# Second norm of a modulated block: where scale and shift are applied, and on which layout of the rows

**Profile.** One profiled execution on the slowest core, in us unless ns is written; L12 is line 12 of the kernel. 1 busy time (PEld: TensorE's weight loads), 2 busy tenths in 40 slices (PEclk: granted clock), 3 DMA queues, 4 the chain that ended last, 5 costly groups with the idle time before them and its releaser, 6 DMA issues. The chain is left out here.

```text
span 505.7 us, 10252 instructions
## 1 busy us (share of the span) xinstructions
PE 423.4 (84%) x2694; PEld 345.0 (68%) x2694; DVE 384.7 (76%) x1003; ACT 316.9 (63%) x970; POOL 309.5 (61%) x393
## 2 busy tenths in 40 slices
PE   4489865999999999998856666999999739999992
PEld 3236443576767777776736566899999729999991
DVE  3899578799999999985458598277777617888881
ACT  1268536799999999998755111166666416666660
POOL 1046720499999999999940006777777733555443
PEclk9699876899999999999985977999999959999996
DMA  8699940000101101002103205699888649400000
GB/s 250 172 324 354 363 148 1 1 23 0 44 9 36 41 0 41 18 25 57 49 21 105 84 1 171 170 288 288 275 255 267 197 154 379 153 29 32 33 31 1
DMA packets 49861, 61.82 MB, mean 122 GB/s; under 512 B 5204, under 2 KB 37959, under 8 KB 49812
## 3 DMA queue, kind: packets, MB, share of 16 engines
q1 hardware_dynamic: 41814, 44.13, 27.7%
q0 software_dynamic: 6240, 16.14, 10.1%
q10 hardware_dynamic: 1758, 0.99, 0.7%
HBM read 36.63 MB, written 24.36 MB: 121 GB/s over the span
## 5 line engine op out<-in xcount | busy, mean ns | idle before, releaser
L1523 PE MATMUL bank<-yz,big 128*128 128x128 f32 x624 | 88.4, 287 | 5.7 <-ACT yz L658 4.2
L1523 PEld LDWEIGHTS bank<-yz,big 128*128 128x128 f32 x624 | 79.0, 198 | 10.4 <-ACT yz L658 6.5
L903 DVE SCALAR_TENSOR_TENSOR big<-bank,cwh,big 128x511 f32<-128x511 f32 (+2 forms) x96 | 71.5, 744 | 4.9 <-ACT big L492 2.7
L663 ACT ACTIVATE M4b<-bank,big 128x128 f32<-128x128 f32 x156 | 44.6, 368 | 29.8 <-PE bank L1523 29.8
L663 ACT ACTIVATE M4a<-bank,big 128x128 f32<-128x128 f32 x156 | 44.6, 369 | 29.2 <-PE bank L1523 29.2
L1228 DVE COPY big<-wall 128x644 f32 (+1 forms) x78 | 50.3, 649 | 7.3 <-issue 5.9
L1262 DVE TENSOR_TENSOR bank<-bank,big 128x128 f32<-128x128 f32 x78 | 23.3, 299 | 38.1 <-PE bank L1530 36.2
L1310 PE MATMUL bank<-hold,wzT 128*128 128x512 f32 (+1 forms) x64 | 37.8, 680 | 11.7 <-DVE big L903 11.7
L768 POOL DMA_INDIRECT xbcT<-token_rows,src_ix x17 | 18.1, 1064 | 47.8 <-DVE src_ix L1208 42.9
L1530 PE MATMUL bank<-big,M4b 128*128 128x128 f32 x312 | 41.9, 278 | 0.3 <-ACT M4b L663 0.3
L1530 PE MATMUL bank<-big,M4a 128*128 128x128 f32 x312 | 41.9, 278 | 0.3 <-ACT M4a L663 0.3
(11 more groups left out here) (292 smaller groups left out, 1131.7 us busy)
## 6 DMA issues: line engine op xcount, KB each, us to landing
big<-w SPq DMA_DIRECT2D x39, 256.0 KB
half_summed_rows<-blank SPq DMA_DIRECT2D x1, 3880.0 KB, 14.8
half_summed_rows<-blank SPq DMA_DIRECT2D x1, 3686.0 KB, 16.1
x_sb<-half_summed_rows SPq DMA_DIRECT2D x14, 194.0 KB, 3.9
xbcT<-half_summed_rows SPq DMA_DIRECT2D x13, 194.0 KB, 4.1
x_sb<-x SPq DMA_DIRECT2D x8, 256.0 KB, 6.9
wall<-w SPq DMA_DIRECT2D x1, 2048.0 KB, 10.6
wall<-w SPq DMA_DIRECT2D x4, 512.0 KB, 10.4
```

The source lines that it names most:

```text
L663: ins = nc.scalar.activation(gT[g % 2][:, k * P:(k + 1) * P], bank[g % 2][:, k * P:(k + 1) * P], ACT.Gelu_apprx_tanh, bias=wc[:, g % 3, WB ...
L903: ins = nc.vector.scalar_tensor_tensor(out=acc[j][:, t:T], in0=o[:, 0:T - t], scalar=cwh[:, j, KC - 1 - t:KC - t], in1=acc[j][:, t:T], op0 ...
L1523: mm = nc.tensor.matmul(bank[n % 2][:, k * P:(k + 1) * P], wc[:, n % 3, k * P:(k + 1) * P], xtT[:, n % 2, :], start=True, stop=True)
```

**Old kernel.**

- median of 3 runs: 508.69 us (508.3 to 509.98)
- profiled execution, its own time: 507.59 us
- its span in the trace: 505.7 us
- busy: TensorE / VectorE / ScalarE / GpSimd: 423.4 / 384.7 / 316.9 / 309.5 us
- last residual row of the scan (L1054) starts: 264.29 us
- router's first maximum (L1142) starts: 284.41 us
- one normalisation on VectorE (L1073), back to back: 0.26 us
- four turns (L1453) at the half clock: 1.06 to 1.11 us

**Task.**

```python
h = _layernorm(x) * (1 + ca) + sa
x = x + ga * attention_like_scan(h)      # projections, conv, SSD scan, gated norm, W_out
h = _layernorm(x) * (1 + cb) + sb        # the second norm
x = x + gb * ffn(h)                      # router logits = h @ w_router, top 2 of 8 experts, gelu MLP
```

**Patch.** The normalised rows, not yet scaled, are turned by TensorE. ScalarE applies scale and shift while it copies the columns out of PSUM, since `1 + cb` and `sb` are then one value per partition. For the rows in DRAM TensorE turns the columns back, and ScalarE copies them out. VectorE now normalises all four chunks of a batch; batches 0 to 2 are normalised in drain slots 1 and 2. TensorE turns batches 0 to 2 in drain slots 2 to 4. The rows of scale and shift are no longer spread by DMA; two more small transposes early on make their columns.

```diff
 # sync
-            sp.wait_ge(b_Y, NC * (NB - 1))
-            for i, dst in enumerate((shB, scB)):
-                sp.dma_start(dst, mod_d[i:i + 1, :, :].broadcast_to([P, NB, P])).then_inc(s_mb, 16)
...
-            for g in range(NB // 2):
-                sp.wait_ge(c_xm, 2 * g + 2)
-                for i in range(2):
-                    b = 2 * g + i
-                    sp.dma_start(row_d[b * T:(b + 1) * T, 0:P]..., xm[g % 2][...]).then_inc(c_h2[g], 16)
+            for b in range(NB):
+                sp.wait_ge(c_xm, b + 1)
+                sp.dma_start(row_d[b * T:(b + 1) * T, 0:P]..., xm[b % 4]...).then_inc(c_h2[b // 2], 16)
 # scalar
-            def normalised(b):
...
             def columns(b):
                 act.wait_ge(c_T, b + 1)
-                wait(act, c_lg, b - 1)
-                nc.scalar.activation(h2T[b % 2][:, :], bank[b % 2][:, :], ACT.Copy).then_inc(c_ev, 1)
+                wait(act, c_bk, b - 1)
+                nc.scalar.activation(h2T[b % 2][:, :], bank[b % 2][:, :], ACT.Identity, scale=mod[:, 4, b:b + 1],
+                                     bias=mod[:, 3, b:b + 1]).then_inc(c_ev, 1)
+            def turned_rows(b):
+                act.wait_ge(c_bk, b + 1)
+                if b > 3:
+                    act.wait_ge(c_h2[(b - 4) // 2], 32)
+                nc.scalar.activation(xm[b % 4], bank[3 + 4 * (b % 2)][:, :], ACT.Copy).then_inc(c_xm, 1)
             def drain(i):
...
-                if i >= 2:
-                    normalised(i - 2)
+                if i >= 3:
+                    columns(i - 3)
             phase_b(act, slot, drain)
-            normalised(3)
+            turned_rows(0)
+            columns(2)
             rstds(4, slice(NT - NP, NT))
...
+            for b in range(3, NB):
+                turned_rows(b - 2)
                 columns(b)
+            turned_rows(NB - 2)
+            turned_rows(NB - 1)
 # vector
             def normal(b):
-                g, i = b // 2, b % 2
-                dve.wait_ge(c_nm, 1 if b < NB - 2 else 2)
-                for c in range(NC // 2, NC):
+                dve.wait_ge(s_rs, 3 if b < NB - 2 else 4)
+                wait(dve, c_T, b - 3)
+                for c in range(NC):
...
-            def scale(b):
...
-            def shift(b):
...
             def drain(i):
                 if i == 0:
                     mean_var(3, slice(0, NT - NP), NB + NT - NP)
+                if i == 1:
+                    normal(0)
                 if i == 2:
-                    offsets(3, slice(0, NT - NP), c_nm)
-                    normal(0)
-                if i == 3:
-                    dve.wait_ge(s_mb, 32)
                     normal(1)
-                    scale(0)
-                if i == 4:
                     normal(2)
-                    scale(1)
-                    shift(0)
             phase_b(dve, slot, drain)
             mean_var(4, slice(NT - NP, NT), NB + NT)
...
+            for b in range(3, NB):
                 normal(b)
-                scale(b - 1)
-                shift(b - 2)
...
 # tensor
             def turn(b):
-                pe.wait_ge(c_xm, b + 1)
+                pe.wait_ge(c_nv, b + 1)
...
+            def turn_back(b):
+                wait(pe, c_xm, b - 1)
+                for c in range(NC):
+                    mm = nc.tensor.transpose(bank[3 + 4 * (b % 2)][:, c * P:(c + 1) * P], h2T[b % 2][:, c * P:(c + 1) * P], ident)
+                mm.then_inc(c_bk, 1)
+            def drain(i):
+                if i == 1:
+                    pe.wait_ge(s_moe, 16 * 7)
+                if i >= 2:
+                    turn(i - 2)
-            phase_b(pe, slot, lambda i: None)
-            pe.wait_ge(s_moe, 16 * 7)
-            for b in range(NB + 1):
-                if b < NB:
-                    turn(b)
-                if b > 0:
-                    logits(b - 1)
+            phase_b(pe, slot, drain)
+            for b in range(NB - 2):
+                logits(b)
+                if b:
+                    turn(b + 2)
+                turn_back(b)
+            logits(NB - 2)
+            logits(NB - 1)
+            turn_back(NB - 2)
+            turn_back(NB - 1)
 # count_up(k), ahead of the product that writes bank 3 or 7
+                pe.wait_ge(c_xm, NB - 1 + k)
```

More of the change, by code:

```diff
@@ L77, in build @@
     sum_d = nc.dram_tensor("half_summed_rows", [TK * P, ROW], F32, kind="Internal").ap()
-    mod_d = nc.dram_tensor("modulation_rows", [4, NB, P], F32, kind="Internal").ap()
+    mod_d = nc.dram_tensor("gate_rows", [2, NB, P], F32, kind="Internal").ap()
     with ExitStack() as ctx:
@@ L180, in build @@
         nhalf = sb("nhalf", [P, 1])
-        xh2 = [big[:, 2 * i:2 * i + 2, :].rearrange("p b t -> p (b t)") for i in range(2)]
-        xm = [big[:, 4 + 2 * i:6 + 2 * i, :].rearrange("p b t -> p (b t)") for i in range(2)]
+        xh2 = [big[:, i, :] for i in range(4)]
+        xm = [big[:, 4 + i, :] for i in range(4)]
         h2T = M4
-        shB, scB = (xbcT[:, 0, 2 * i:2 * i + 2, :].rearrange("p k (a d) -> p (k a) d", d=P) for i in range(2))
         NP = 2 * NC
@@ L268, in build @@
         s_mr2 = sem("mod_rows_product")
-        s_mr, s_md, s_mb = sem("mod_rows"), sem("mod_rows_stored"), sem("mod_rows_spread")
-        c_nm, c_xh, c_sx, c_xm, c_T, c_ev, c_lg = (sem("c_offsets"), sem("c_normalised"), sem("c_scaled"), sem("c_shifted"),
-                                                   sem("c_transposed"), sem("c_columns"), sem("c_logits"))
+        s_mr, s_md = sem("mod_rows"), sem("mod_rows_stored")
+        c_xm, c_T, c_ev, c_lg, c_bk = (sem("c_rows"), sem("c_transposed"), sem("c_columns"), sem("c_logits"),
+                                       sem("c_turned_back"))
         c_h2 = [sem(f"c_rows_stored_{g}") for g in range(NB // 2)]
@@ L387, in _ @@
             sp.wait_ge(s_mr, 1)
-            sp.dma_start(mod_d.rearrange("i b d -> b i d"), modrow[:, :, :]).then_inc(s_md, 16)
+            sp.dma_start(mod_d.rearrange("i b d -> b i d"), modrow[:, 2:4, :]).then_inc(s_md, 16)
             sp.wait_ge(s_md, 16)
-            for dst, i in ((gaB, 2), (gbB, 3)):
+            for dst, i in ((gaB, 0), (gbB, 1)):
                 sp.dma_start(dst[:, :, :], mod_d[i:i + 1, :, :].broadcast_to([P, NB, P])).then_inc(s_gB, 16)
@@ L429, in _ @@
                     x_rows(2 * j + par - 2)
-            sp.wait_ge(b_Y, NC * (NB - 1))
-            for i, dst in enumerate((shB, scB)):
-                sp.dma_start(dst, mod_d[i:i + 1, :, :].broadcast_to([P, NB, P])).then_inc(s_mb, 16)
             for b in (NB - 2, NB - 1):
                 x_rows(b)
-            for g in range(NB // 2):
-                sp.wait_ge(c_xm, 2 * g + 2)
-                for i in range(2):
-                    b = 2 * g + i
-                    sp.dma_start(row_d[b * T:(b + 1) * T, 0:P].rearrange("(c p) d -> p c d", p=P),
-                                 xm[g % 2][:, i * T:(i + 1) * T].rearrange("p (c d) -> p c d", d=P)).then_inc(c_h2[g], 16)
+            for b in range(NB):
+                sp.wait_ge(c_xm, b + 1)
+                sp.dma_start(row_d[b * T:(b + 1) * T, 0:P].rearrange("(c p) d -> p c d", p=P),
+                             xm[b % 4].rearrange("p (c d) -> p c d", d=P)).then_inc(c_h2[b // 2], 16)
             sp.wait_ge(t_tab, 1)
@@ L882, in gate_columns @@
                 dve.wait_ge(s_pre, 5)
-                nc.vector.tensor_copy(mod[:, 2, :], bank[7][:, 2 * P:2 * P + NB]).then_inc(s_prd, 1)
+                nc.vector.tensor_copy(mod[:, 2:5, :], bank[7][:, 2 * P:2 * P + 3 * NB].rearrange("p (i b) -> p i b", b=NB)).then_inc(s_prd, 1)
             def conv_weights():
@@ L1060, in slot @@
                                        chunk(x_sb, k)).then_inc(s_st, 1)
-            def spread(ap, b):
-                return ap[:, b:b + 1, :].broadcast_to([P, NC, P])
             def normal(b):
-                g, i = b // 2, b % 2
-                dve.wait_ge(c_nm, 1 if b < NB - 2 else 2)
-                for c in range(NC // 2, NC):
+                dve.wait_ge(s_rs, 3 if b < NB - 2 else 4)
+                wait(dve, c_T, b - 3)
+                for c in range(NC):
                     k = NC * b + c
-                    ins = nc.vector.tensor_scalar(xh2[g % 2][:, i * T + c * P:i * T + (c + 1) * P], x_sb[:, b, c, :],
+                    ins = nc.vector.tensor_scalar(xh2[b % 4][:, c * P:(c + 1) * P], x_sb[:, b, c, :],
                                                   mv[:, 0, k:k + 1], rstd[:, k:k + 1], ALU.subtract, ALU.mult)
                 ins.then_inc(c_nv, 1)
-            def scale(b):
[L1079 to L1087, removed]
-            def shift(b):
-                rows_ = xm[b // 2 % 2][:, b % 2 * T:(b % 2 + 1) * T].rearrange("p (c d) -> p c d", d=P)
-                dve.wait_ge(c_sx, b + 1)
-                nc.vector.tensor_tensor(rows_, rows_, spread(shB, b), ALU.add).then_inc(c_xm, 1)
             def drain(i):
@@ L1097, in drain @@
                     mean_var(3, slice(0, NT - NP), NB + NT - NP)
+                if i == 1:
```

(27 more changed lines are left out.)

**Predicted.** TensorE was to lead up to the router's first maximum: 279.7 at full clock plus 1.7 for a slow round gives 281.4 in place of 284.4, so 3.0 us earlier and 505.7 us in all, range 503.6 to 508.2.

**Outcome.** New time over old: 0.988, so faster.

The changed kernel takes 502.08 us (median of 4 runs, 500.11 to 503.14), the kernel before 508.85 us in the same comparison (508.3 to 509.98). The ratio is 0.988, with a 95% interval of 0.985 to 0.9909, so 4.6 to 7.6 us less.

What follows compares the result with a forecast made beforehand.

Steps and rivals of the forecast that it cites:

- one wait of 0.83 us for a row store: Kernel before, scan's end to router's first maximum: VectorE's chain was said to hold one 0.83 us wait for a buffer.
- That VectorE led before and TensorE leads after: Scan's end to first maximum: VectorE loses 16 scale and shift passes, about 10 us; TensorE leads with four more turns per batch.
- near 273: VectorE, keeping 32 normalisations of about 0.26 us, was forecast to be done near 273 and no longer lead.
- The price of a round, 1.78 at the full clock: TensorE per batch: four turns 0.44 us and logits 0.89, about 1.78 us at the full clock.
- The start of the first logits, forecast at 267.0: Turns 0, 1 and 2 run in the drain from about 262.5 and end near 267, ahead of logits 0.
- The slow round: TensorE's rounds: the clock's rise near 269 costs one slow round, 1.7 us; logits end near 281.4, not 284.4.
- the sum at the full clock, 279.7: From near 267: logits 0 with turn back 1.3, five rounds 8.9, tail 2.5, all at full clock, give 279.7.
- the rise near 269: TensorE's clock: the earlier work should lift it to full near 269, costing one slow round of 1.7 us.
- the forecast's own prices of a round, 4.1 and 1.78: TensorE per batch: about 4.1 us at the half clock (logits 1.91, four turns 1.1), about 1.78 at the full.
- The other side that was named: TensorE at half clock through all rounds, ending near 294, kernel about 518 us; slower by over 0.3% had chance 0.09.
- Two evacuations were put at 0.60 us each: ScalarE's two evacuations per batch, 0.60 us each, were said to fit beside TensorE's work.
- the tail of the stretch, put at 2.5 us: End of the rounds, before the first maximum: two evacuations and the last logits, 2.5 us.

**Why the prediction was right in its direction and too small.**

**The main cause.** Before, VectorE's chain set the time between the scan's end and the router's first maximum, with two waits for row stores in it. The change moves that chain to TensorE, with a head start in the scan's drain. From the last gating product to the first maximum the traces show 24.53 us before and 19.57 us after, 4.96 of the 6.8 us by which the medians differ. In the chain of the kernel before, VectorE's shift passes (L1093), the row stores and VectorE's scale passes (L1085) release each other:

```profile
269.73 0.70 DVE big L1093
...
270.87 2.51 DMA token_rows<-big
...
273.50 0.17 DVE big L1085
...
275.24 2.50 DMA token_rows<-big
...
277.86 0.45 DVE big L1085
...
278.47 0.69 DVE big L1093
```

```profile
273.50 0.69 DVE L1085 TENSOR_TENSOR big<-big,xbcT 128x512 f32<-128x512 f32 x1 [0.77 <-DMA token_rows<-big]
```

Two runs lie on the way from 24.53 to 19.57; each figure is of one trace, and two traces of the changed kernel differ by 0.31. Leaving VectorE's 16 scale and shift passes out of the kernel before, with room for all eight batches so that no pass waits for a store, makes it 20.31 us (4.22 less). With the head start as well, ScalarE freed from normalising and TensorE's clock full earlier (from about 264.4 in place of 272.3), it is 16.56 us, measured with the changed kernel without turning back (3.75 less). Turning back adds 3.01. The head start is needed: the changed kernel with nothing of the second norm in the drain took as long as the kernel before (ratio 0.9998, 25.02 us), though that run also takes out of the drain what the kernel before does there. With only TensorE's first three turns put behind the scan the stretch grew by 1.34 us.

**The waits for stores: one of two was counted.** The prediction named one wait of 0.83 us for a row store. VectorE waited twice, 0.77 us at 273.50 and 0.83 at 277.86. More room for the rows, with all passes kept, might therefore have gained up to 1.6 us (an estimate, the sum of the two waits). No run tests it, so the 4.22 us are not split between the passes and the room.

**That VectorE led before and TensorE leads after: right.** Filler products that held TensorE's clock at the full level in the kernel before left the time where it was (ratio 0.9999). In the changed kernel VectorE was done normalising at 273.05, as forecast ("near 273"), and waited 6.99 us for the logits. Without the turn backs a round fell from 1.77 to 1.33 us.

**The price of a round, 1.78 at the full clock: right**, 1.77 in the chain. The start of the first logits, forecast at 267.0, was 267.33, in a run whose scan ended 0.59 us later.

**The slow round: wrong, and this is the step that failed.** The forecast took the sum at the full clock, 279.7, and added 1.7 for one round at the half clock, because the clock "should" rise near 269. It was full from about 267.0, as the first logits began, and no round ran slow: from the first logits to the first maximum it took 12.71 us, where the forecast had 12.7 without the slow round and 14.4 with it. The stretch came out 1.95 us shorter than forecast (19.57 in place of 21.52): 1.7 of that is the slow round, and the rest is that the logits began 0.26 earlier, counted from the last gating product.

No run shows this term: the rise near 269 and the 1.7 were estimates of the author, and neither came from the rows. In the kernel before, TensorE worked without a break from 270.47, and the clock was full at about 275.6, 5.1 us later. The traces give no fixed delay: in the changed kernel the rise came 4.6 us after the start of unbroken work (262.44) in one trace and 3.0 us (260.74) in the other, and 6.0 us (267.98) with nothing in the drain. As for the size, the forecast's own prices of a round, 4.1 and 1.78, are 2.3 apart. Measured, with nothing in the drain, where the clock was full only at about 273.9, the first logits and turn back took 2.56 in place of 1.33 us, 1.23 more. With the three turns put behind the scan it was full at about 268.6, and the first logits took 0.43 us longer. So in these two runs, whose turns started later (267.98 and 264.86), the logits did begin slow; in the changed kernel they did not.

**The range.** Without the slow round the forecast would have been 504.0 us, inside a range that ended at 503.6 but 2 us over the median. Of those 2 us, 0.26 is the earlier start of the logits, and the traces place 0.6 to 0.7 behind the first maximum, where the forecast had no gain of its own. The remainder, about 1 us, is open: single executions of the changed kernel ran from 500.11 to 503.14 us, and the point at which the scan ends differed by 1.7 us (258.77 to 260.47) between two traces of that same kernel. A range that reached only 2.1 us below the forecast was too narrow beside that spread and a doubtful term of 1.7.

**The other side that was named**, a half clock through all rounds and 518 us, did not come: the granted clock was 1.00 from about 267 until after the first maximum, and TensorE had no break from 262.44 until after 278.

**A small miss without effect.** Two evacuations were put at 0.60 us each; the one with scale and shift took 0.78. Only the last one lies on the chain, and the tail of the stretch, put at 2.5 us, took 2.53 (277.51 to 280.04).

**What to carry to other kernels.**

When a stage's chain moves to TensorE, price its rounds at both clocks (here 1.77 us measured at the full, and about 4.1 at the half, an estimate from the 1.91 and 1.1 of the kernel before), and take the start of its unbroken work in the new order from the rows. At what point the clock rose was not the same from trace to trace here (3.0 to 6.0 us after that start in four traces), so it belongs in the range and not in the sum as one round figure. Work that a change adds to an engine pays when the engine can begin in the drain of the stage before: here the same instructions, with the logits begun 4 us later, gained nothing (ratio 0.9998). And as long as the chain lay on VectorE, TensorE's full clock was worth nothing here (ratio 0.9999). Where a chain runs through a buffer that a store must free, count every such wait: more room may be part of the gain (here up to 1.6 us, an estimate from the two waits of 0.77 and 0.83).

**What the hardware showed that was not expected.**

The clock's fall and rise moved between two runs of one kernel. In the first trace of the changed kernel it fell at about 260.2 and was full again at about 267.0, which is 6.6 us after the last gating product; in the second it fell at about 257.0 and was full at about 263.8, 5.0 us after that product. The stretch of the second trace is 0.31 us shorter.

An evacuation of 128x512 by ScalarE took longer with scale and shift from columns (774 ns) than as a plain copy (596 ns). The groups of instructions of the changed kernel, 264 to 281 (busy us, mean ns, idle before):

```profile
L618 ACT ACTIVATE big<-bank 128x512 f32<-128x512 f32 x8 | 4.7, 596 | 5.2 <-PE bank L1422 5.1
L610 ACT ACTIVATE M4b<-bank,mod 128x512 f32<-128x512 f32 x4 | 3.1, 774 | 1.1 <-PE bank L1406 1.1
```

In the kernel before, the plain copy into the same buffer (L627, M4a) took 598 ns. The difference in the changed kernel is 178 ns, so 89 ns for each of the two column operands; that is an estimate, which holds if the function, which also differs (Copy and Identity), costs nothing. No run separates the two.
